# A graph-attention layer on one core: GpSimd takes an epilogue, four scaled copies and a quarter of the weights of eleven loads

### What is the reference?

```python
# N = 4096 nodes, 64 features; adj is an int32 matrix of 0 and 1
Wh = x @ W
e = leaky_relu((Wh @ a1)[:, None] + (Wh @ a2)[None, :], 0.2)
attention = softmax(where(adj > 0, e, -9e15), axis=1)
h = elu(attention @ Wh)
out = layernorm(x + h, axis=-1)     # (v - mean) / sqrt(var + 1e-5)
```

### What was edited?

1. `SUMMED` names ten other loads, from 3 to 26. Six of the scaled copies stay on ScalarE and four (k = 2, 4, 6, 8) go to GpSimd, which also still does all the additions.
2. For parts 0 and 1 (the first 2048 nodes) GpSimd does the division, the elu's two sums and, as before, the extension with x, the centring and the scaling. A max or min fused with an addition on VectorE becomes two instructions on GpSimd. VectorE keeps the transposes, the row sums and the sums of squares. The steps stand behind other loads.
3. For eleven loads between 39 and 54 (`SHARED`) ScalarE makes the mask and VectorE the weights of 1536 of the 2048 columns. GpSimd makes the last 512 in three instructions (`share`). TensorE waits for both; the ring's buffer is free when both have read it.
4. The last two parts of four tiles become one part of eight with one set of transposes, whose steps from the division on run in halves. The tail's mean is no instruction of its own: the centring multiplies the row sum by -1/64. The middle part's variance moves earlier, and its scaling stands ahead of the tail's extension on GpSimd.
5. At the start, `xt` and the first load come as one transfer each instead of two, `make_first_mask(0)` stands behind the first `exp_rows`, and three more idle matmuls run while TensorE waits.

```diff
-PARTS = ((0, 0, 8), (0, 8, 8), (1, 0, 8), (1, 8, 4), (1, 12, 4))
-TAIL = (3, 4)
+PARTS = ((0, 0, 8), (0, 8, 8), (1, 0, 8), (1, 8, 8))
+EARLY_PARTS = (0, 1)
+MIDDLE = 2
+TAIL = 3
+HALVES = (slice(0, 4), slice(4, 8))
 TURN_AT = (34, 35, C_FROM + 1)
-DIVIDE_AT = (36, 37, C_FROM + 2)
-ADD_H_AT = (38, 40, C_FROM + 3)
-EXP_AT = (40, 41, C_FROM + 6)
-ADD_EXP_AT = (39, 41, C_FROM + 4)
-AVERAGE_AT = (41, 43, C_FROM + 5)
-SQUARE_AT = (46, 48, TOTAL - 1)
-SUM_SQ_AT = (45, 47, TOTAL - 1)
+EXTEND_AT = (34, 35)
+DIVIDE_AT = (36, 37)
+EXP_AT = (40, 41)
+RELU_AT = (38, 40)
+ADD_EXP_AT = (42, 43)
+AVERAGE_AT = (45, 47, C_FROM + 4)
+CENTRE_AT = (46, 48)
+SQUARE_AT = (51, 53, TOTAL - 1)
+SUM_SQ_AT = (50, 52, C_FROM + 6)
+SCALE_AT = (52, 54)
...
-SUMMED = (5, 7, 9, 11, 13, 15, 17, 19, 21, 23)
+SUMMED = (3, 6, 8, 11, 13, 16, 18, 21, 23, 26)
+CLOSE_AT = A_LOADS - 2
+SHARED = (39, 41, 43, 44, 46, 47, 49, 50, 51, 53, 54)
...
+                if n - RING in SHARED:
+                    sp.wait_ge(edges_ready, SHARED.index(n - RING) + 1)
...
+            def divide(p):
+                pool.wait_ge(dve_steps[p], TURN_HIGH)
+                pool.tensor_tensor(h_s[p][:, :, :], h_s[p][:, :, :], over_cols(rden[p][:, :]), ALU.mult)\
+                    .then_inc(pool_steps[p], 1)
+            def add_h(p):
+                pool.wait_ge(pool_steps[p], P_H)
+                pool.wait_ge(act_steps[p], EXP_H)
+                pool.tensor_scalar(flat(h_s[p][:, :, :]), flat(h_s[p][:, :, :]), 0.0, 0.0, ALU.max, ALU.add)\
+                    .then_inc(pool_steps[p], 1)
+                pool.wait_ge(pool_steps[p], P_RELU)
+                pool.tensor_tensor(flat(xe_s[p][:, :, :]), flat(xe_s[p][:, :, :]), flat(h_s[p][:, :, :]), ALU.add)\
+                    .then_inc(pool_steps[p], 1)
+            def add_exp(p):
+                pool.tensor_scalar(flat(exp_s[p][:, :, :]), flat(exp_s[p][:, :, :]), 1.0, 0.0, ALU.min, ALU.add)\
+                    .then_inc(pool_steps[p], 1)
+                pool.wait_ge(pool_steps[p], P_CAP)
+                pool.tensor_tensor(flat(xe_s[p][:, :, :]), flat(xe_s[p][:, :, :]), flat(exp_s[p][:, :, :]), ALU.add)\
+                    .then_inc(pool_steps[p], 1)
...
+            def scale_probs(k):
+                n = SUMMED[k]
+                pool.wait_ge(probs_ready, n + 1)
+                pool.wait_ge(den_added, QUARTERS * max(k - 2, 0))
                 for c in range(QUARTERS):
                     cols = slice(c * BANK, (c + 1) * BANK)
+                    pool.tensor_scalar(scaled[:, k % 2, cols], probs[:, n % PROBS, cols], v[:, n, D:D + 1], 0.0,
+                                       ALU.mult, ALU.add).then_inc(pool_scaled, 1)
+            def add_scaled(k):
+                if k % 2:
+                    pool.wait_ge(act_scaled, k // 2 + 2)
+                for c in range(QUARTERS):
+                    cols = slice(c * BANK, (c + 1) * BANK)
+                    if k % 2 == 0:
+                        pool.wait_ge(pool_scaled, QUARTERS * (k // 2 - 1) + c + 1)
                     if k > 1:
                         pool.wait_ge(den_added, QUARTERS * (k - 2) + c + 1)
                     pool.tensor_tensor(den_sum[:, cols], den_sum[:, cols], scaled[:, k % 2, cols], ALU.add)\
                         .then_inc(den_added, 1)
+            def share(k):
+                n = SHARED[k]
+                if k:
+                    pool.wait_ge(own_probs_ready, k)
+                pool.wait_ge(r_kept, QUARTERS)
+                pool.tensor_scalar(own[:, 0, :], r_late[:, own_cols], 1.0, q[:, tile_of(n):tile_of(n) + 1],
+                                   ALU.min, ALU.max).then_inc(capped_ready, 1)
+                pool.wait_ge(adj_landed[n % RING], landed(n))
+                pool.tensor_scalar(own[:, 1, :], ring[:, n % RING, own_cols], 1.0, 0.0, ALU.min, ALU.max)\
+                    .then_inc(edges_ready, 1)
+                pool.wait_ge(capped_ready, k + 1)
+                pool.wait_ge(edges_ready, k + 1)
+                pool.wait_ge(probs_used, n - PROBS + 1)
+                pool.tensor_tensor(probs[:, n % PROBS, own_cols], own[:, 0, :], own[:, 1, :], ALU.mult)\
+                    .then_inc(own_probs_ready, 1)
...
             for k in range(1, len(SUMMED)):
+                if k % 2 == 0:
+                    scale_probs(k)
                 add_scaled(k)
             pool.wait_ge(edgeless_ready, 1)
             pool.wait_ge(xn_landed, 16)
-            extend_x(0)
-            extend_x(1)
-            centre(0)
-            centre(1)
-            scale(0)
-            scale(1)
-            extend_x(2)
-            centre(2)
+            for n in range(A_LOADS, C_FROM):
+                if n in SHARED:
+                    share(SHARED.index(n))
+                for p in EARLY_PARTS:
+                    if n == EXTEND_AT[p]:
+                        extend_x(p)
+                    if n == DIVIDE_AT[p]:
+                        divide(p)
+                    if n == RELU_AT[p]:
+                        add_h(p)
+                    if n == ADD_EXP_AT[p]:
+                        add_exp(p)
+                    if n == CENTRE_AT[p]:
+                        centre(p)
+                    if n == SCALE_AT[p]:
+                        scale(p)
+            extend_x(MIDDLE)
+            centre(MIDDLE)
+            scale(MIDDLE)
             pool.wait_ge(y_stored[0], 16)
-            for p in TAIL:
-                extend_x(p)
-            scale(2)
+            for g in range(2):
+                extend_tail(g)
...
+                if n in SHARED:
+                    cols = slice(0, BLOCK - BANK)
+                    act.activation(mask[:, n % MASKS, cols], ring[:, n % RING, cols], ACT.Relu).then_inc(mask_ready, 1)
+                else:
+                    act.activation(held(mask[:, n % MASKS, :], n), held(ring[:, n % RING, :], n), ACT.Relu)\
+                       .then_inc(mask_ready, 1)
...
-                if n - MASKS + 1 in SUMMED:
-                    scale_probs(SUMMED.index(n - MASKS + 1))
+                behind = n - MASKS + 1
+                if behind in SUMMED:
+                    k = SUMMED.index(behind)
+                    if k == 0:
+                        scale_probs(behind, den_sum[:, :], 0)
+                    if k == 1:
+                        act.wait_ge(x_sum_ready, 1)
+                    if k % 2:
+                        scale_probs(behind, scaled[:, k % 2, :], k - 2)
...
+                if n in SHARED:
+                    cols = slice(0, BLOCK - BANK)
+                    dve.scalar_tensor_tensor(out=probs[:, n % PROBS, cols], in0=r_now[:, cols],
+                                             scalar=q[:, tile_of(n):tile_of(n) + 1], in1=mask[:, n % MASKS, cols],
+                                             op0=ALU.max, op1=ALU.min).then_inc(probs_ready, 1)
+                    return
...
+            def sum_tail(g):
+                dve.wait_ge(tail_dve[g], T_RES)
+                dve.reduce_sum(row_sum[TAIL][:, HALVES[g]], xe_s[TAIL][:, HALVES[g], :], AX_X).then_inc(tail_dve[g], 1)
+            def centre_tail(g):
+                tiles = HALVES[g]
+                dve.wait_ge(tail_dve[g], T_ROW_SUM)
+                dve.scalar_tensor_tensor(out=h_s[TAIL][:, tiles, :], in0=over_cols(row_sum[TAIL][:, tiles]),
+                                         scalar=-1.0 / D, in1=xe_s[TAIL][:, tiles, :], op0=ALU.mult, op1=ALU.add)\
+                   .then_inc(tail_dve[g], 1)
...
             dve.wait_ge(y_stored[0], 16)
-            for step in (turn_den, turn_low, turn_high):
-                for p in TAIL:
-                    step(p)
-            for step in (divide, add_h, add_exp, average, centre, sum_squares):
-                for p in TAIL:
-                    step(p)
-            for p in TAIL:
-                invert(p)
-                scale(p)
+            turn_den(TAIL)
+            turn_low(TAIL)
+            turn_high(TAIL)
+            for step in (divide_tail, add_h_tail, add_exp_tail, sum_tail, centre_tail, sum_squares_tail, scale_tail):
+                for g in range(2):
+                    step(g)
 
...
                 pe.wait_ge(probs_ready, n + 1)
+                if n in SHARED:
+                    pe.wait_ge(own_probs_ready, SHARED.index(n) + 1)
```

More of the change, by code:

```diff
@@ L124, in by_part @@
         def by_part(name, *cols):
-            of = [sb(f"{name}{p}", [P, tiles, *cols]) for p, (_, _, tiles) in enumerate(PARTS[:TAIL[0]])]
-            return of + [of[0][:, 0:4], of[0][:, 4:8]]
+            of = [sb(f"{name}{p}", [P, tiles, *cols]) for p, (_, _, tiles) in enumerate(PARTS[:TAIL])]
+            return [*of, of[0]]
         den_s = by_part("den_s", SQUARE)
@@ L145, in gat_layer @@
         w_landed = sem("w_landed")
-        xt_landed = [sem(f"xt_landed{w}") for w in range(2)]
+        xt_landed = sem("xt_landed")
         xn_landed = sem("xn_landed")
         adj_landed = [sem(f"adj_landed{s}") for s in range(RING)]
-        rest_landed = sem("rest_landed")
```

(135 more changed lines are left out.)

60 lines of the change are left out of this document (29 added, 31 removed).

### What does the profiler show before the change?

How to read it: one execution, slowest core, us unless ns; L and a number is a source line. 1 busy time by engine, 2 the same in 40 slices (tenths; PEclk the granted TensorE clock), 3 DMA queues, 4 the chain that set the end, 5 groups by cost and what they waited for, 6 DMA issues and landing times.

```text
span 211.9 us, 4193 instructions
## 1 busy us (share of the span) xinstructions
PE 187.8 (89%) x1764; PEld 61.5 (29%) x1764; DVE 185.4 (88%) x175; ACT 156.0 (74%) x116; POOL 77.3 (37%) x66
## 2 busy tenths in 40 slices
PE   8798999968899899999999979989999999999600
PEld 7133232212222222222223212222223225564200
DVE  2159999688989988779999999999999997999994
ACT  2059875999999999999993796777778565861142
POOL 3002003049997989891007800211530000060480
PEclk9999999999999999999999999999999999999985
DMA  5999999999999999999999999999867778700002
GB/s 172 349 426 428 418 421 418 421 422 424 413 422 421 415 422 421 416 421 421 419 422 419 421 422 422 416 422 418 306 199 268 226 237 283 265 3 2 0 0 99
DMA packets 17971, 70.65 MB, mean 333 GB/s; under 512 B 1312, under 2 KB 9888, under 8 KB 10784
## 3 DMA queue, kind: packets, MB, share of 16 engines
q1 hardware_dynamic: 17952, 70.39, 83.6%
HBM read 69.34 MB, written 1.05 MB: 332 GB/s over the span
## 4 chain that ended last, share of the span: by engine, by line
PE 32%; ACT 22%; DVE 19%; issue 12%; DMA 12%; POOL 2%; SPq 0%; DVEq 0%; ACTq 0%
PE ps L698 29%; ACT mask L361 12%; DVE probs L471 9%; DMA ring<-in_adj 8%; ACT scaled L396 5%; DMA xt_s<-in_xt 3%; POOL den_sum L324 2%; DVE h_s L517 1%; DVE xe_s L523 1%; DVE xe_s L529 1%; ACT scaled L424 1%; PE ps L669 1%; DVE row_sum L534 1%; PE ps L677 1%; DVE h_s L512 1%
## 5 line engine op out<-in xcount | busy, mean ns | idle before, releaser
L698 PE MATMUL ps<-probs,v 128*32 128x512 f32 (+1 forms) x1648 | 163.7, 545 | 10.1 <-DVE probs L471 9.3
L361 ACT ACTIVATE mask<-ring 128x2048 bf16<-128x2048 int32 (+1 forms) x71 | 119.5, 1712 | 23.5 <-DVE probs L471 18.1
L471 DVE SCALAR_TENSOR_TENSOR probs<-ps,q,mask 128x2048 f32<-128x2048 f32 (+1 forms) x57 | 122.5, 2193 | 11.1 <-ACT mask L361 9.4
L698 PEld LDWEIGHTS ps<-probs,v 128*32 128x32 f32 x1648 | 50.1, 110 | 121.4 <-issue 74.8
L324 POOL TENSOR_TENSOR den_sum<-den_sum,scaled 128x512 f32<-128x512 f32 x36 | 45.1, 1286 | 13.8 <-ACT scaled L396 13.8
L471 DVE SCALAR_TENSOR_TENSOR probs<-r_late,q,mask 128x1024 f32<-128x1024 f32 (+1 forms) x14 | 25.1, 1808 | 0.0
L297 POOL TENSOR_TENSOR xe_s<-edgeless,iso 128x512 f32<-128x512 f32 (+1 forms) x5 | 4.4, 871 | 49.4 <-DVE den L501 49.3
L396 ACT ACTIVATE scaled<-probs,v 128x2048 f32<-128x2048 f32 x9 | 17.9, 1990 | 0.0
L291 POOL TENSOR_TENSOR v<-v 128x768 f32<-128x768 f32 (+1 forms) x2 | 3.4, 1722 | 31.4 <-DVE v L478 17.8
L306 POOL TENSOR_TENSOR h_s<-xe_s,mean 128x512 f32<-128x512 f32 x3 | 4.5, 1507 | 25.9 <-DVE mean L536 25.9
L300 POOL TENSOR_TENSOR xe_s<-xe_s,xn_s 128x512 f32<-128x512 f32 (+1 forms) x5 | 10.1, 2019 | 0.4
(11 more groups left out here) (76 smaller groups left out, 69.5 us busy)
## 6 DMA issues: line engine op xcount, KB each, us to landing
ring<-in_adj SPq DMA_DIRECT2D x55, 1024.0 KB, 12.8
ring<-in_adj SPq DMA_DIRECT2D x18, 512.0 KB, 5.4
xt_s<-in_xt SPq DMA_DIRECT2D x2, 512.0 KB, 5.6
xn_s<-in_xn SPq DMA_DIRECT2D x1, 1024.0 KB, 23.5
out<-h_s SPq DMA_DIRECT2D x3, 256.0 KB, 5.5
out<-h_s SPq DMA_DIRECT2D x2, 128.0 KB, 2.0
weights_s<-in_weights SPq DMA_DIRECT2D x1, 129.0 KB, 2.1
```

What stands on the lines that cost most here:

```text
L361: act.activation(held(mask[:, n % MASKS, :], n), held(ring[:, n % RING, :], n), ACT.Relu)\
L471: dve.scalar_tensor_tensor(out=held(probs[:, n % PROBS, :], n), in0=r_now.rearrange("p (c n) -> p c n", c=QUARTERS)[:, :, cols_of(n)], sca ...
L698: mm = pe.matmul(ps[quarter(c), SUM_BANKS[sums_at(n)][part], cols_of(n)], v[:, jt, part * SQUARE:(part + 1) * SQUARE], probs[:, n % PROBS, ...
```

### How long did it take before?

| | |
|---|---|
| time, median of 3 runs | 212.87 us (212.59 to 213.7) |
| the profiled execution: its own time, its span | 213.72 us, 211.9 us |
| busy, share of the span: TensorE, VectorE, ScalarE, GpSimd | 89%, 88%, 74%, 37% |
| `probs` on VectorE, 128x2048, mean of the line's first group | 2193 ns |
| mask on ScalarE, mean | 1712 ns |
| DMA: read from HBM, mean rate over the span | 69.34 MB, 332 GB/s |
| chain that ended last: PE, ACT, DVE, issue, DMA, POOL | 32%, 22%, 19%, 12%, 12%, 2% |

### Faster or slower?

Change in run time: +2.0%.

The changed kernel takes 216.93 us (median of four runs, 216.29 to 219.12) against 213.0 us for the kernel before; the ratio is 1.020, 95% interval 1.012 to 1.028. The profiled execution takes 216.34 us, with a span of 214.2 us against 211.9 us. The four runs spread over 2.8 us: their spans are 214.2, 214.2, 215.4 and 217.0 us at mean granted clocks of 0.981, 0.965, 0.957 and 0.953.

The account below looks back on a forecast made before the run. ScalarE was taken to bound 60 to 100 us and VectorE 100 to 145 us, with TensorE gapless from 139 us. The sum was 212.9 - 7 - 2.4 - 1 + 3 = 205.5 us, between 199.5 and 211 us.

Parts of the forecast that it names:

- 7 us from four copies taken off ScalarE: First stage: four scaled copies of 1.9 us leave ScalarE, so TensorE starts its closing run about 7 us earlier.
- 2.4 us from a relieved VectorE: From 100 to 145 us: VectorE loses divisions, elu sums and a quarter of eleven loads; TensorE wins back 2.4 us idle.
- 1 us from the tail: End of the kernel: fewer small instructions in the tail give about 1 us.
- 3 us for GpSimd: Loads 34 to 54: TensorE waits for GpSimd's quarter at some loads, costing 3 us.
- The total of GpSimd's work: Loads 34 to 54: 33 us of quarters plus 25 us or more of epilogue, near 60 us in about 55 us.
- The strongest way to slower: GpSimd's scalar instructions cost 1.3 us and more; `den_sum`'s closing and shared loads wait, about 217 us; slower by over 0.5%: 0.10.

### Why was the prediction wrong?

The forecast was 205.5 us: 7 us from four copies taken off ScalarE, 2.4 us from a relieved VectorE, 1 us from the tail, less 3 us for GpSimd. The kernel takes 216.93 us against 213.0 us.

**The main cause of the slowdown is that GpSimd's two new tasks meet at the same loads, which costs TensorE 6.9 us of waiting.** From 110 to 173 us GpSimd works, with no pause over 0.2 us, on the epilogue of two parts and on the quarters of eleven loads. TensorE, which needs the quarters in order, stands still for 6.9 us in four gaps at loads 39 to 44. With either task alone there is no such gap and the kernel is faster than before: without the quarters it took 208.33 us, with the quarters and the epilogue's division and sums back on VectorE 210.01 us. Shortening four of GpSimd's instructions by 1.31 us each, with nothing moved, gave 211.57 us. TensorE's waits for the quarters fell to 2.5 us with it. The last is the closest test, for it changes only how long GpSimd works.

**The term that failed most is the one for GpSimd's quarters: 3 us were forecast, 7.7 us measured.** That is the difference of the stretch from the sum over `den_sum` to the merge behind load 66, 88.2 us with the quarters and 80.5 us without. The total of GpSimd's work was forecast at near 60 us, and 60.6 us of work was measured within these 63 us, but partly by luck: the quarters took 28.4 us and not 33, the epilogue of the two parts 32.2 us and not 25. One quarter costs 0.69 + 0.61 + 1.28 = 2.6 us, within the forecast of 2.2 to 3.9. What failed is the step from a total to a wait. The forecast set 60 us of work against 55 us of time, and took 3 us of the difference. But the work isn't spread: 16 us of the epilogue stand in GpSimd's program ahead of the first quarter, and a quarter that comes late stops TensorE even if GpSimd could catch up later. Between loads 39 and 44, which take TensorE 2.57 us each, GpSimd has four quarters and six instructions of the epilogue to do. From load 46 on there is less of the epilogue between the quarters, and no gap is left. The wait had to be read by going through GpSimd's program load by load.

**The strongest way to slower was named, with 217 us, but for a reason that was half right.** It wanted scalar instructions of 1.3 us and more. Those of the quarters and the copies took 0.61 to 0.69 us; the four of the epilogue took 1.93 us. It also had the closing of `den_sum` waiting, which started 2.6 us earlier instead. That its 217 us agree with the measured 216.93 us is chance.

**The 7 us from four copies taken off ScalarE were not there.** The forecast read that ScalarE was busy for 40.00 of 40 us from 60 to 100 us and stood in the chain, and took its saved time for gained time. Measured: the sum over `den_sum` starts 2.6 us earlier, and the copies have no share in it. With them back on ScalarE it started another 0.7 us earlier. The 2.6 us are the new start (1.9 us) and the new list of loads (about 1.4 us), less these 0.7 us; the forecast had neither gain. ScalarE did set the pace before, but the new list alone, with all ten copies on ScalarE, already gave it pauses (37.80 of the 40 us busy). What the copies would have given with the old list no run shows. The row beside the 40.00 already showed that 7 us were too many for that stretch. TensorE was busy for 37.53 of the 40 us, and counted by its instructions (296 products at 2.58 us for 24, four pairs of spread rows at 1.05 us) it had 36.0 us of work, so at most 4 us could be won there, whatever ScalarE lost. Some of what ScalarE lost came back as new waits: VectorE waited 4.3 us for GpSimd's copies to release buffers, and ScalarE waited 9.1 us for TensorE's spread rows.

**VectorE's relief was worth more than forecast**, 3.5 us instead of 2.4: without the quarters the stretch from the sum to the merge took 80.5 us against 84.0 us before. From 100 to 145 us TensorE did 416 of its matmuls of 0.107 us instead of 388. The forecast had counted only the 2.4 us that TensorE's busy time left over. That busy time hid some pauses: 380 products and the sum over `den_sum` in that stretch are 41.7 us of work at TensorE's own pace, which leaves 3.3 us and not 2.4.

**The ends gave nothing instead of 1 us.** The tail became 0.25 us shorter, but the middle part's row sum and sum of squares, moved ahead of the last weights, cost TensorE 0.9 us. Putting them and GpSimd's order of the tail back, on the kernel without quarters, took the time from 208.33 to 207.24 us.

Side by side, forecast and measured: the first stage -7 and -2.6 us, VectorE's relief -2.4 and -3.5 us, the ends -1 and +0.7 us, GpSimd's quarters +3 and +7.7 us. The measured terms add up to +2.3 us, the difference of the two spans. The forecast of 205.5 us missed by 4.7 us on the quarters and by 4.4 us on the first stage; only together do these two turn the forecast gain into a loss.

What stays open: 1.3 to 1.6 us of the 3.9 us. The profiled execution of the changed kernel is 2.6 us longer than that of the kernel before, the medians differ by 3.9 us. The timed runs at 217.5 and 219.1 us show lower mean clocks (0.957 and 0.953), but so does one of 216.3 us (0.965) to a lesser degree, and none of the longer ones has a trace. The kernel with the copies back on ScalarE, which has the same four gaps, spreads as widely (215.7 to 218.66 us); the five others stay within 1.2 us each, but one of 13 later runs of the kernel before took 215.71 us where the rest took 212.78 to 214.21.

### What carries over to other kernels?

Work that moves to an idle engine needs a timetable, not a total: write down in that engine's program order when each result is done and when its reader wants it, above all where two new tasks share the engine. An engine that is busy all the time bounds a stage only by as much as the next busiest engine can be compressed; count that one's instructions at their own pace, since its busy share hides short pauses. Here 40.00 of 40 us stood beside 36.0 us of TensorE's work, so 4 us was the most that the stretch could give, and the copies gave none of it. When two changes go to one engine, time each alone: here the stretch where they work was 3.5 and 1.7 us shorter than before with either of them, and 4.2 us longer with both.

### What did the runs show of the hardware?

- On GpSimd the pair of operations sets the time of a 128x512 f32 scalar instruction with constants: (max, add) and (min, add) took 1.93 us, (min, max) 0.61 us in the same places with the same tiles, written in place both times. The pair (mult, add) with a column as the first scalar took 0.69 us. "GPSIMD Engine Reference" of the Trainium skill (its section 3.1, Elementwise) gives 769 ns as the best case for 512 elements; the 0.61 us here is below that, and the 1.93 us is 2.5 times it.
- GpSimd's two-input instructions of 128x512 took 1.28 us in most places. The same page of the Trainium skill gives about 2.6 cycles an element for them at 1.2 GHz, by which an estimate is 1.1 us. The 1.28 us are near it; the 1.04 us of those with a broadcast operand are below it. But the sum of `xe_s` and `xn_s` took 3.2 us from 110 to 119 us in every kernel here and 2.15 us in the last stage, and the centring 2.04 us in the last stage against 1.04 us in the stretch behind load 46. The division at 118.36 us took 3.10 us and the one right behind it about 1.0 us. VectorE reads `r_late` in SBUF instead of PSUM from 102 to 120 us and in the last stage; its weights beside the long division took 3.38 us, where three others from `r_late` took 6.87 us together. No run took that apart.
